# Last adapter of a fused transformer block in two PSUM banks, and the routing groups cut at sequence 6

### Which function is being tuned?

```python
# second adapter, one weight set for each sequence
z = relu(einsum('bsh,bhk->bsk', hidden, Wd) + bd)
y = hidden + einsum('bsk,bkh->bsh', z, Wu) + bu
normed = (y - mu) * rsqrt(var + EPS) * g + b
# routing: 2 of 4 groups of experts by their two best scores, then 4 experts
scores = sigmoid(xf @ router_weight.T)
s_choice = scores + router_bias
...
_, topk_idx = lax.top_k(masked, TOP_K)
w = take_along_axis(scores, topk_idx, axis=1)
w = w / (w.sum(-1, keepdims=True) + 1e-20) * ROUTED_SCALE
# experts
for e in range(E):
    y_e = silu(xf @ w_gate[e].T) * (xf @ w_up[e].T) @ w_down[e].T
    out = out + combine[:, e:e + 1] * y_e
x = x + out
```

### What was edited?

`ROUTE` becomes sequences 0 to 2, 3 and 4, 5 alone, 6 and 7 together. The last adapter reads its transposed input and its hidden product in `p_pair[1]` and writes its output in `p_a`; its residual and bias products (`adapter1_base`) are issued around the hidden product, its up products (`adapter1_up`) between the transposes and the logits of sequence 6. Two filler products are added ahead of it. The count of places for group 2 goes to `p_pair[0]` straight behind, and fillers of `start_experts` change from 14 and 6 to 16. VectorE does group 2's sums and ranks between the residuals and statistics of sequences 6 and 7, and its choices and destinations before the statistics of sequence 7. ScalarE's `scores(2)` moves up, and GpSimd sends two tiles in group 2 and four in group 3. Tile loads and the numbers 24 and 79 stay.

```diff
-    ROUTE = [(0, 3), (3, 5), (5, 7), (7, 8)]
+    ROUTE = [(0, 3), (3, 5), (5, 6), (6, 8)]
...
+        def p_ad1_in(b):
+            return p_pair[1] if b == NB - 1 else p_c
...
         def places_bank(h):
             if h < EARLY_GROUPS - 1:
                 return p_tok
-            return p_pair[1] if h == EARLY_GROUPS else p_a
+            if h == len(ROUTE) - 1 or h < EARLY_GROUPS:
+                return p_a
+            return p_pair[0] if h == EARLY_GROUPS else p_c
...
             rstd(NB - 1, mv_c, rstd_c, s_mvc, s_rsc)
+            for k in range(2):
+                send(2, k)
             for k in range(4):
-                send(2, k)
-            for k in range(2):
                 send(3, k)
...
-                    pe.wait_ge(s_deq, NB)
-                    pe.wait_ge(s_dest, EARLY_GROUPS)
+                    pe.wait_ge(s_silu, NP * NB)
                 for k in range(DK):
                     for j in range(TB):
-                        ins = pe.transpose(p_ad1(b)[:, k * S + j * P:k * S + (j + 1) * P],
+                        ins = pe.transpose(p_ad1_in(b)[:, k * S + j * P:k * S + (j + 1) * P],
...
+            def adapter1_base(b, j):
                 if b < PE_BIAS:
                     pe.wait_ge(s_x1b, b + 1)
+                    pe.matmul(p_ad1(b)[:, j * D:(j + 1) * D], ident[:], x1b[:, j, :], start=True, stop=False)
+                else:
+                    pe.wait_ge(s_p1[b % 2], N_P1 * seq(b))
+                    if b == NB - 1:
+                        pe.wait_ge(s_deq, NB)
+                        pe.wait_ge(s_dest, EARLY_GROUPS)
+                    pe.matmul(p_ad1(b)[:, j * D:(j + 1) * D], ident[:], xs[:, TB * b + j, :],
+                              start=j == 0 or b < NB - 1, stop=False, skip_group_check=b == NB - 1 and j == 1)
+                    pe.matmul(p_ad1(b)[:, j * D:(j + 1) * D], ones[0:1, :], bup[b % 2][0:1, :], start=False, stop=False,
+                              skip_group_check=b == NB - 1 and j == 1)
+
+            def adapter1_up(b, j):
+                pe.wait_ge(s_zr, b + 1)
+                ins = pe.matmul(p_ad1(b)[:, j * D:(j + 1) * D], zk[:, j * P:(j + 1) * P], wup[b % 2][:],
+                                start=False, stop=True, skip_group_check=b == NB - 1 and j == 1)
...
             ffn_out(NB - 1, 1)
+            keep_clock(p_tok[:, 512:1024], 2)
             adapter1_in(NB - 1)
+            adapter1_base(NB - 1, 0)
             adapter1_hidden(NB - 1)
+            adapter1_base(NB - 1, 1)
             normed_by_width(NB - 2)
+            adapter1_up(NB - 1, 0)
             logits(NB - 2)
-            adapter1_out(NB - 1)
+            adapter1_up(NB - 1, 1)
+            places(2)
...
                 if n == 1:
-                    pe.wait_ge(s_dest, EARLY_GROUPS + 1)
+                    pe.wait_ge(s_zr, NB)
...
-                keep_clock(p_pair[0][:, :], 14)
-                places(2)
-                keep_clock(p_pair[0][:, :], 6)
-                pe.wait_ge(s_dest, EARLY_GROUPS)
+                keep_clock(p_tok[:, 512:1024], 16)
+                pe.wait_ge(s_dest, EARLY_GROUPS + 1)
...
             normed_by_width(NB - 1)
-            steps(1, 3)
+            steps(1, 2)
             logits(NB - 1)
-            steps(3, 8)
+            steps(2, 8)
...
             hidden_integers(NB - 1, 1)
+            scores(2)
             normed_rows(NB - 3, 0)
...
             hidden_residual(NB - 1, 0)
+            group_sums(2)
             adapter1_stats(NB - 2)
             hidden_residual(NB - 1, 1)
+            group_ranks(2)
             adapter1_norm(NB - 2)
-            keep_logits(NB - 2)
-            group_sums(2)
-            adapter1_stats(NB - 1)
-            group_ranks(2)
             top_experts(2)
             choices(2)
+            keep_logits(NB - 2)
             weights(2)
             destinations(2)
+            adapter1_stats(NB - 1)
             adapter1_norm(NB - 1)
```

More of the change, by code:

```diff
@@ L695, in adapter1_hidden @@
                 for k in range(DK):
-                    ins = pe.matmul(p_ad1(b)[:, 0:S], wdn[b % 2][:, k, :], x1T[:, k, :], start=k == 0, stop=k == DK - 1)
+                    ins = pe.matmul(p_ad1_in(b)[:, 0:S], wdn[b % 2][:, k, :], x1T[:, k, :], start=k == 0, stop=k == DK - 1)
                 ins.then_inc(s_zk, 1)
+            def adapter1_base(b, j):
+                if b < PE_BIAS:
+                    pe.wait_ge(s_x1b, b + 1)
+                    pe.matmul(p_ad1(b)[:, j * D:(j + 1) * D], ident[:], x1b[:, j, :], start=True, stop=False)
[8 more added lines that the diff above has]
+                              skip_group_check=b == NB - 1 and j == 1)
@@ L699, in adapter1_out @@
+            def adapter1_up(b, j):
+                pe.wait_ge(s_zr, b + 1)
+                ins = pe.matmul(p_ad1(b)[:, j * D:(j + 1) * D], zk[:, j * P:(j + 1) * P], wup[b % 2][:],
+                                start=False, stop=True, skip_group_check=b == NB - 1 and j == 1)
+                if j == TB - 1:
+                    ins.then_inc(s_yk, 1)
             def adapter1_out(b):
                 pe.wait_ge(s_zr, b + 1)
-                if b < PE_BIAS:
-                    pe.wait_ge(s_x1b, b + 1)
@@ L704, in adapter1_out @@
                 for j in range(TB):
[L705 to L711, removed]
@@ L712, in adapter1_out @@
-                ins.then_inc(s_yk, 1)
+                    adapter1_base(b, j)
+                    adapter1_up(b, j)
             def normed_by_width(b):
@@ L717, in normed_by_width @@
                     pe.wait_ge(s_lg, b)
+                    pe.wait_ge(s_dest, len(ROUTE) - 1)
                 for k in range(DK):
@@ L741, in places @@
                     p_tok_use["places"] = h + 1
+                elif h < EARLY_GROUPS:
+                    pe.wait_ge(s_deq, NB)
+                elif h == len(ROUTE) - 1:
+                    pe.wait_ge(s_xf, NB)
                 elif h == EARLY_GROUPS:
@@ L744, in places @@
                 else:
-                    pe.wait_ge(s_deq, NB)
-                    if h >= EARLY_GROUPS:
-                        pe.wait_ge(s_xf, NB)
+                    pe.wait_ge(s_lg, NB - 1)
                 pe.matmul(out_[:, 0:n * E], before[:], mask_b[:, lo:hi, :], start=True, stop=False,
@@ L1025, in adapter1_x @@
                 act.wait_ge(s_x1T, b + 1)
-                copy(x1T[:].rearrange("p k t -> p (k t)"), p_ad1(b)[:, :]).then_inc(s_x1Te, 1)
+                copy(x1T[:].rearrange("p k t -> p (k t)"), p_ad1_in(b)[:, :]).then_inc(s_x1Te, 1)
             def adapter1_relu(b):
                 act.wait_ge(s_zk, b + 1)
-                act.activation(zk[:], p_ad1(b)[:, 0:S], ACT.Relu, bias=bdn[b % 2][:, 0:1]).then_inc(s_zr, 1)
+                act.activation(zk[:], p_ad1_in(b)[:, 0:S], ACT.Relu, bias=bdn[b % 2][:, 0:1]).then_inc(s_zr, 1)
             def normed_by_width(b):
@@ L1141, in _ @@
             normed_by_width(NB - 2)
-            scores(2)
             normed_rows(NB - 2, 0)
```

### What does the profiler show before the change?

How to read it: one execution, slowest core, us unless ns; L and a number is a source line. 1 busy time by engine, 2 the same in 40 slices (tenths; PEclk the granted TensorE clock), 3 DMA queues, 4 the chain that set the end, 5 groups by cost and what they waited for, 6 DMA issues and landing times.

```text
span 369.1 us, 7448 instructions
## 1 busy us (share of the span) xinstructions
PE 330.7 (90%) x1906; PEld 249.6 (68%) x1906; DVE 271.6 (74%) x887; ACT 206.5 (56%) x421; POOL 176.7 (48%) x220
## 2 busy tenths in 40 slices
PE   8977798999996939979887978999999999999994
PEld 3543676868685738866554466878888888888841
DVE  1489899999999999899952655783456556555596
ACT  1558778778789736994554057555544444443301
POOL 4510001212121038786774157777777777655630
PEclk9988999999999976999995698999999999999999
DMA  6635367757554006273272635898855554679696
GB/s 218 206 89 91 110 135 251 219 103 240 145 202 72 0 8 137 88 149 111 91 154 71 189 96 139 213 236 237 277 185 153 170 150 134 193 216 365 238 358 227
DMA packets 56119, 61.53 MB, mean 167 GB/s; under 512 B 10754, under 2 KB 51213, under 8 KB 56080
## 3 DMA queue, kind: packets, MB, share of 16 engines
q1 hardware_dynamic: 47440, 41.83, 43.4%
q0 software_dynamic: 6864, 16.86, 13.0%
q10 hardware_dynamic: 1776, 2.38, 1.9%
HBM read 39.85 MB, written 23.15 MB: 171 GB/s over the span
## 4 chain that ended last, share of the span: by engine, by line
PE 50%; DVE 32%; issue 7%; POOL 5%; ACT 4%; DVEq 0%; ACTq 0%; POOLq 0%
PE p_tok L847 18%; PE p_tok L869 9%; PE p_pair L838 5%; DVE cb L1255 4%; PE p_tok L571 3%; POOL sent L527 3%; DVE cb L1260 2%; DVE gb L1244 2%; DVE q L1269 2%; DVE ya L1208 2%; DVE ya L1204 2%; DVE yk L1204 2%; DVE bn_c L1196 1%; DVE bn_a L1196 1%; DVE q L1229 1%
## 5 line engine op out<-in xcount | busy, mean ns | idle before, releaser
L847 PE MATMUL p_tok<-gate_up,x1T 128*128 x316 | 82.2, 383 | 0.0
L527 POOL DMA_INDIRECT sent<-rows,dest x64 | 63.9, 998 | 29.0 <-issue 18.0
L1478 DVE SCALAR_TENSOR_TENSOR ya<-zk,act,p_tok 128x128 f32<-128x128 f32 x79 | 27.4, 347 | 52.9 <-ACT zk L1060 51.7
L847 PEld LDWEIGHTS p_tok<-gate_up,x1T 128*128 128x128 f32 x316 | 54.6, 193 | 4.2
L935 ACT ACTIVATE x1T<-p_pair 128x256 f32<-128x256 f32 x79 | 30.2, 383 | 39.4 <-PE p_pair L838 39.4
L869 PE MATMUL p_tok<-down,za 128*128 x158 | 48.4, 388 | 0.0
L1060 ACT ACTIVATE zk<-p_tok 128x128 f32<-128x128 f32 x79 | 22.0, 278 | 35.4 <-PE p_tok L847 35.4
L558 POOL DMA_INDIRECT done<-zb,home x31 | 30.9, 997 | 10.9 <-issue 5.5
L838 PE MATMUL p_pair<-ident,act 128*128 128x128 f32 x158 | 30.6, 276 | 1.5 <-DVE dest L1407 1.5
L869 PEld LDWEIGHTS p_tok<-down,za 128*128 128x128 f32 x158 | 24.1, 192 | 6.9 <-issue 1.0
L838 PEld LDWEIGHTS p_pair<-ident,act 128*128 128x128 f32 x158 | 22.3, 143 | 9.5 <-issue 1.9
(11 more groups left out here) (275 smaller groups left out, 739.8 us busy)
## 6 DMA issues: line engine op xcount, KB each, us to landing
act<-sent SPq DMA_DIRECT2D x79, 129.0 KB, 2.5
gate_up<-in_gate_upT SPq DMA_DIRECT2D x4, 1024.0 KB, 6.8
rows<-done SPq DMA_DIRECT2D x8, 512.0 KB, 7.1
sent<-pad SPq DMA_DIRECT2D x17, 129.0 KB, 5.2
ga<-in_l_gamma SPq DMA_DIRECT2D x16, 128.0 KB, 3.2
be<-in_l_beta SPq DMA_DIRECT2D x16, 128.0 KB, 4.5
down<-in_downT SPq DMA_DIRECT2D x4, 512.0 KB, 7.7
xTb<-in_xT SPq DMA_DIRECT2D x7, 256.0 KB, 3.0
```

What stands on the lines that cost most here:

```text
L527: pool.indirect_dma_start(out=sent[:, :], in_=rows[:, t % RT, c, :], in_offset=None, out_offset=bass.IndirectOffsetOnAxis(ap=dest[:, t, c: ...
L847: ins = pe.matmul(p_tok[:, n % 2 * 512:n % 2 * 512 + 2 * HI], xTe[n % 2][:, k, :], gate_up[:, bass.ds(e, 1), k, :], start=k == 0, stop=k = ...
L1478: dve.scalar_tensor_tensor(he[n % 2], sg[n % 2], xr[n % XR][:, D + 1:D + 2], p_tok[:, n % 2 * 512 + HI:n % 2 * 512 + 2 * HI], ALU.mult, AL ...
```

### What were the times without the change?

| | us |
|---|---|
| time before, median of 3 runs | 369.75 |
| lowest, highest | 369.39, 371.92 |
| the profiled execution's own time | 370.94 |
| its span, first to last instruction | 369.1 |

### What was predicted before the run?

TensorE's slow chain was taken to bound the expert start, then the last sends: 9 us earlier, about 3 us waiting at tile 24, about 6 kept, 1 off for plane loads and clock, 5 gained: 364.9 us, range 361.5 to 368.3.

### Faster or slower?

| | before | after |
|---|---|---|
| median of 12 runs, us | 370.77 | 368.02 |
| lowest to highest | 369.03 to 373.42 | 365.09 to 369.37 |
| span of the profiled execution | 369.1 | 365.9 |

A forecast was written before the change was run, and what follows sets the result against it.

The forecast's parts named there:

- The slow stretch before the experts: TensorE before the expert tiles: its own chain sets the pace, at granted clock 0.50 up to 205.6 us.
- a low clock there would hardly matter: TensorE's last adapter after the change: the first tile load, not this chain, opens the experts, so a low clock matters little.
- The start of the experts: Middle group's destinations at about 201 us, first tile at 204 to 205 behind its load; experts start about 9 us earlier.
- The last sends: Last group's destinations at 226 us, sixteen sends end at 246, tile 24 opens at 252.7; TensorE waits about 3 us.
- What remains after tile 24: From tile 24 to the end: about 6 us kept, less 1 us for closing plane loads and a clock fall; 5 us gained.
- GpSimd's last give-back: GpSimd gives 79 tiles back at about 1.28 us each, ending near 348 against 355, which allows as much gain.
- The slower side: Tile 24's wait drops the clock; four-tile group delays sends, give-backs, plane loads 8 us more: about 373 us; over 1% slower 0.04.

### Why was the prediction right, and where a term was too small?

The main cause of the measured 0.9% is two effects of opposite sign. Issuing the last adapter's residual and bias products early, with two fillers, keeps TensorE's clock up and, with the middle group's earlier routing, lets the expert tiles start 8 us earlier; the new cut of the groups puts 16 instead of 8 sends behind the last destinations and takes back about 2 us of a gain that would have been 5.5 (0.9852 without it, 0.9912 with it; the intervals just touch). With the early products and the old cut (and the middle group routed in the old order) the kernel took 365.57 us, 0.9852 of before [0.9816, 0.9889]; with the new cut and the old adapter 370.87 us, 0.9985 [0.9958, 1.0012]; with both 368.02 us, 0.9912 [0.9887, 0.9937].

The mechanism was forecast; its size was not. The forecast was 5 us and 364.9 us, the measured gain is 3.3 us, and 368.02 us lies 0.3 us inside the upper end of the stated range (368.3). The prediction gave 0.68 to a gain of over 1% and 0.28 to a time within 1%, and the second came about. Of the 3.1 us between 364.9 and 368.02, 1.0 us is that it started from 369.75 us for the kernel before, whose 12 runs have a median of 370.77.

**The slow stretch before the experts.** The prediction said that the last adapter ran at the lower clock in front of the expert tiles. Right, and that clock was itself most of the cost: the granted clock was 0.50 (1.2 GHz) in 200 to 206 us, after TensorE had been busy for only 2.8 of 5 us in the stretch 190 to 195. With 11 filler products (products whose results nobody reads) in those waits of the kernel before and nothing moved, the clock stayed at 1.00 (2.4 GHz) and the kernel took 367.51 us, 0.9891 [0.9852, 0.9931]. So most of what the early products give can be had by fillers alone; how much their new place adds isn't separated, since 0.9852 and 0.9891 have overlapping intervals, and in one trace of each the span from the first expert load to the end is 161.8 and 162.0 us, against 167.6 before. The page "TensorE: Matmul & The Clock Gate" of the Trainium skill (Part 1: The HAM clock gate) says that the array is throttled by default and that activity releases it; the trace agrees, with 1.00 in the filled waits and 0.50 behind the unfilled ones. The prediction's remark that a low clock there would hardly matter once the products were moved was not tried.

**The start of the experts.** It said that the destinations of the middle group, the rows that its tokens are sent to, come at 201, and the first expert tile at 204 to 205 behind its load. They came at 201.87 and 204.28, with a wait for the load of 1.00 us. Right.

**The last sends.** It said that the last group's destinations come at 226 us, sixteen sends end at 246, and landing (3.1) and load (3.5) open tile 24, the first that needs all sends, at 252.7, where TensorE waits 3 us. The trace has 225.83, tile 24 at 252.56 and a wait of 3.25. The path was right; that tile 24 fits to 0.2 us is luck in part, for two errors cancel. The last send starts at 246.59 and ends at 247.55, 1.5 us late, mostly because two of the sixteen took 1.49 and 1.77 us and not 0.96. From there to the tile it took 5.0 us and not 6.6; the load alone took 2.5 (issued at 250.06). Runs showed that this chain carries to the end: with the last destinations two tiles later, tile 24 came 4.2 us later, 1.5 us of which were there at the first expert load, and the kernel took 371.4 us, 1.0 of before [0.9968, 1.0031]; with them up to three tiles earlier the wait vanished and it took 365.81 us, 0.9848 [0.9789, 0.9907].

**What remains after tile 24: the mis-sized term.** It took 6 us at tile 24 and subtracted 1 us for the closing loads and a fall of the clock together. The measured loss behind tile 24 is 3.1 us in the traces: 6.3 us of lead at tile 24 become 4.9 at the first closing sum and 3.2 at the end. Two parts are seen:

- The clock fell behind the wait of 3.25 us: 0.50 in 254 to 256 us, and three tiles took 6.6 instead of 4.9 us, 1.7 lost. With 14 fillers in the wait the three tiles took 5.0 us at clock 1.00. That loss alone exceeds the allowance. Whether it is a loss at the end could not be told, 366.32 us and 0.9868 [0.9806, 0.9929].
- GpSimd's backlog. The prediction compared only the end of GpSimd's last give-back (348 against 355; 350.4 against 355.3 in the traces, so 4.9 us earlier and not 7) and concluded that it allows the whole gain. But the closing loads, those of the third and fourth result planes, wait for give-backs ahead of the last: before, GpSimd kept up with VectorE there (idle 0.64 us before each); after, it issued one give-back every 1.29 us without a pause until 343 us. The loads moved by 1.7 us only, and TensorE waited 2.74 us for them in the closing sum. With the old cut, where the last send comes 8.0 us earlier, the same loads started at 339.9 instead of 344.6 and the wait was 0.2 us. GpSimd's pace is part of this and not the whole: from one and the same give-back to the loads it took 2.9 us before and 5.1 us after, but 3.0 us with the wait for tile 24 filled, where GpSimd was 0.95 us later still. These 2 us stay open. The page "Perfetto Trace Analysis" of the Trainium skill (DMA Instruction — SWDGE (GPSIMD)) says that such an instruction's bar ends with its descriptors, not with the data; the trace agrees, with bars of 0.96 us and a median of 4.0 us to landing for the sends.

**The slower side.** A time of 373 us through a delay of 8 us did not come about; but the run with the last destinations two tiles later shows that the change had little reserve: that one step cost 3.3 us, the whole gain.

### What carries over to other kernels?

A queue that an engine works off at a fixed rate is not shortened by starting it early if its last items are released late: look at when the last release comes and how many items stand behind it, not at the first. When routing is cut into groups, make the last group small; here the larger last group cost about 0.6%, with intervals that just touch, and the new cut without the early products gave nothing that could be measured. And before moving work to fill TensorE's short waits, try a few fillers in them: eleven gave 1.1% [0.7, 1.5], no less than the whole change with its 0.9% [0.6, 1.1].

### What did the runs show of the hardware?

- Indirect DMAs of 128 rows mostly followed each other on GpSimd at one in 1.26 us (0.96 + 0.30) for sends and one in 1.29 for give-backs. Single sends took up to 1.77 us, so the last sixteen of the changed kernel came to one in 1.35 us.
- A wait of TensorE of 3.25 us, itself behind full work, was followed by a lower clock: 0.77 in 252 to 254 and 0.50 in 254 to 256 us. Waits of 3.47 and 3.82 us in two other runs were followed by a mean clock of 0.83 in 252 to 262 us. The same wait filled with 14 products left it at 1.00.
- The closing loads of 512 KB took a median of 6.9 to 7.1 us to land in all eight traces, whether they began at 339.9 or at 348.5 us (the DMA share was 1.09 in 352 to 354 us, before and after); so their end moved with their start.
